# Two attention layers over 32 batches: a new order of work on every engine, with the slots at both ends written out

## The diff under test

The order of the pieces in every engine's `slot` function is new, and so are the order and the banks in `TURNS`. A slot now spans four stages: `live(-1)` marks work for batch `s+1` (its layer 0 key and value projection, its layer 0 query, its first key half), `live(0)` for `s`, `live(1)` for `s-1` and `live(2)` for `s-2`. Layer 0 pieces stand between the softmax pieces, and the output product of a batch is cut into quarters. Slots now run from -1 to 33; -1 to 3 and 30 to 33 are written out, and 4 to 29 run in the loop. The work that stood ahead of the slots for batch 0 now stands in slots -1 and 0, and three weight splits (`w1o_high`, `w1o_low`, `more_weights` with its VectorE part) hang on pieces of batch 0. `k_high` waits for the scores that read the half it writes, instead of all eight groups. The operations and their shapes are the same, but for the output product's cuts. The lines taken out of the `slot` functions are those shown above, and are left out here.

```diff
-TURNS = [("q_1", -1, 0), ("w1", -2, 1), ("v_0", 0, 1), ("q_2", -1, 0), ("q_3", -1, 0),
-         ("v_1", 0, 0), ("oT", 0, 1), ("oW", 0, 1), ("w0", -1, 1), ("xT", 0, 0), ("q_0", 0, 0)]
+FIRST_SLOT, LAST_SLOT = -1, NB + 1
+LOOP_START, LOOP_END = 4, NB - 2
+
+TURNS = [("w0", -2, 1), ("q_3", -1, 0), ("oT", 0, 1), ("oW", 0, 1), ("v_0", 0, 0), ("xT", 0, 0), ("v_1", 0,
+         1), ("q_0", 0, 0), ("q_1", 0, 1), ("w1", -1, 0), ("q_2", 0, 1)]
...
         def slots(eng, slot):
-            slot(0, 0, 0)
-            slot(1, 1, 1)
-            with eng.Fori(1, NB // 2 - 1) as pair:
-                slot(pair * 2, 0, 2)
-                slot(pair * 2 + 1, 1, 3)
-            slot(NB - 2, 0, NB - 2)
-            slot(NB - 1, 1, NB - 1)
-            slot(NB, 0, NB)
+            for n in range(FIRST_SLOT, LOOP_START):
+                slot(n, n % 2, n)
+            with eng.Fori(LOOP_START // 2, LOOP_END // 2) as pair:
+                slot(pair * 2, 0, LOOP_START)
+                slot(pair * 2 + 1, 1, LOOP_START + 1)
+            for n in range(LOOP_END, LAST_SLOT + 1):
+                slot(n, n % 2, n)
...
                 wait(sp, kv_done, 1, c, 1)
                 wait_near(sp, c - 2, u)
                 sp.dma_start(kv_table[u][PAD:PAD + CTX, :], kv0[:, :]).then_inc(kv_out[u], 16)
+                if first(c):
+                    sp.wait_ge(small_split, 4)
+                    load_weight(w1o_stage, w1o, w1o_in)
...
             def slot(s, u, kind):
...
+                live = lambda stage: 0 <= kind - stage < NB
+                if live(2):
                     store(s - 2)
...
+                if live(-1):
                     store_kv(s + 1, 1 - u)
...
+                if 0 <= kind - 0 < NB - 2:
+                    next_inputs(s, u)
             slots(sp, slot)
...
                 pool.tensor_tensor(xT_lo[:, :, :], xT_in[u][:, :, :], xT_hi[:, :, :].bitcast(F32),
                                    ALU.subtract).then_inc(xT_done, 1)
             def row_numbers(c, u):
+                if first(c):
+                    pool.wait_ge(idx_steps, 2)
                 pool.tensor_copy(row_now[u][:, :], first_row[:, bass.ds(c, 1), :].rearrange("p b t -> p (b t)")).then_inc(row_copied, 1)
...
                 pool.tensor_tensor(ms1_eps[:, :], ms1[:, :], eps1[:, :], ALU.add).then_inc(ms1_eps_done, 1)
                 wait(pool, ms1_eps_done, 1, c, 1)
                 pool.tensor_tensor(rs1[:, :], ms1_eps[:, :], half[:, 0:2], ALU.pow).then_inc(rs1_done, 1)
+                if first(c):
+                    w1o_low()
...
             def slot(s, u, kind):
...
+                live = lambda stage: 0 <= kind - stage < NB
+                if live(0):
+                    rows_ready(s, u)
+                if live(2):
+                    normalise(s - 2, 3)
+                if live(0):
+                    gather_rows(u)
+                if live(2):
+                    normalise(s - 2, 4)
+                if live(0):
+                    split_xT(s, u)
+                if live(1):
+                    root1(s - 1)
+                if live(2):
+                    normalise(s - 2, 5)
+                    normalise(s - 2, 6)
+                    normalise(s - 2, 7)
+                if live(-1):
                     split_ctxT(s + 1, 1 - u)
...
+                if live(1):
+                    normalise(s - 1, 0)
+                if live(-1):
+                    root0(s + 1, 1 - u)
+                if live(1):
+                    normalise(s - 1, 1)
+                if live(-1):
                     row_numbers(s + 1, 1 - u)
...
+                if live(1):
+                    normalise(s - 1, 2)
             slots(pool, slot)
...
+
+            def w1o_high():
+                act.wait_ge(w1o_in, 16)
+                act.activation(w1o_hi[:, :, :], w1o_stage, ACT.Copy).then_inc(w1o_hi_done, 1)
...
                     last = act.activation(q0[:, t, :], g_ps[:, t * D:(t + 1) * D], ACT.Copy,
                                           scale=rs[u][:, t:t + 1])
                 last.then_inc(q0_done, 1)
+                if first(c):
+                    more_weights()
...
                 for t in range(TT):
                     last = act.activation(junk[:, 3 + t, :], x1[u][:, t, :], ACT.Square, scale=ROOT, accum_out=ms1[:, t:t + 1])
                 last.then_inc(ms1_done, 1)
+                if first(c):
+                    w1o_high()
...
             def k_high(c, k):
                 wait(act, pe_k, 2, c, k + 1)
-                wait(act, pe_s, NG, c - 1, NG)
+                wait(act, pe_s, NG, c - 1, 4 * k + 4)
...
             act.wait_ge(gamma_scaled, 1)
             small_high(0, w0q_hi[:, :, :], 0)
             act.wait_ge(ms_set, 1)
-            squares(0, 0)
             small_high(1, w0kv_hi[:, :, 0, :], 1)
             small_high(2, w0kv_hi[:, :, 1, :], 1)
             act.wait_ge(w1v_in, 16)
             act.activation(w1v_hi[:, :, :], w1v_stage, ACT.Copy).then_inc(w1v_hi_done, 1)
...
             def slot(s, u, kind):
...
+                live = lambda stage: 0 <= kind - stage < NB
+                if live(2):
+                    exponentials(s - 2, 4)
+                if live(1):
+                    out_high(s - 1)
+                if live(2):
+                    c_high(s - 2, 0)
+                    q_high(s - 2, 3)
+                    pT_copy(s - 2, 2)
+                    exponentials(s - 2, 5)
+                if live(1):
+                    squares1(s - 1, 1 - u)
+                if live(2):
+                    pT_copy(s - 2, 3)
+                if live(1):
+                    v_copy(s - 1, 1 - u, 0)
+                    normed1(s - 1, 1 - u)
+                if live(0):
                     layer0_q(s, u)
...
+                if live(1):
+                    x1T_high(s - 1)
+                if live(2):
+                    exponentials(s - 2, 6)
+                    pT_copy(s - 2, 4)
+                if live(1):
+                    v_copy(s - 1, 1 - u, 1)
+                if live(2):
+                    c_high(s - 2, 1)
+                if live(1):
+                    q_high(s - 1, 0)
+                if live(2):
+                    pT_copy(s - 2, 5)
+                    exponentials(s - 2, 7)
+                if live(1):
+                    k_high(s - 1, 1)
+                    q_high(s - 1, 1)
+                if live(2):
+                    pT_copy(s - 2, 6)
+                if live(1):
+                    exponentials(s - 1, 0)
+                if live(-1):
+                    squares(s + 1, 1 - u)
+                if live(2):
+                    c_high(s - 2, 2)
+                    pT_copy(s - 2, 7)
+                if live(1):
+                    q_high(s - 1, 2)
+                    exponentials(s - 1, 1)
+                if live(2):
+                    c_high(s - 2, 3)
+                if live(1):
+                    pT_copy(s - 1, 0)
+                    exponentials(s - 1, 2)
+                    pT_copy(s - 1, 1)
+                if live(-1):
                     kv_scaled(s + 1, 1 - u)
...
+                if live(1):
+                    exponentials(s - 1, 3)
+                if live(0):
                     k_high(s, 0)
...
             slots(act, slot)
...
+                if first(c) and t == 0:
+                    small_low(3, w0o_hi[:, :, :], w0o_lo[:, :, :])
+                    w1q_low()
...
             dve.wait_ge(gamma_scaled, 1)
-            xT_high(0, 0)
-            ctxT_high(0, 0)
             small_low(0, w0q_hi[:, :, :], w0q_lo[:, :, :], 0)
             small_low(1, w0kv_hi[:, :, 0, :], w0kv_lo[:, :, 0, :], 1)
             small_low(2, w0kv_hi[:, :, 1, :], w0kv_lo[:, :, 1, :], 1)
...
             def slot(s, u, kind):
...
+                live = lambda stage: 0 <= kind - stage < NB
+                if live(2):
+                    recip(s - 2, 2)
+                if live(1):
+                    pair_sum0(s - 1, 1)
+                    value_sum0(s - 1, 1)
+                if live(0):
+                    xT_high(s, u)
+                if live(2):
+                    recip(s - 2, 3)
+                    recip(s - 2, 4)
+                if live(1):
+                    out_low(s - 1)
+                if live(2):
+                    maxima(s - 2, 5)
+                    q_low(s - 2, 3)
+                if live(1):
+                    residual0(s - 1, 1 - u)
+                    k_low(s - 1, 0)
+                if live(2):
+                    maxima(s - 2, 6)
+                    c_low(s - 2, 0)
+                    recip(s - 2, 5)
+                if live(1):
+                    x1T_low(s - 1)
+                if live(2):
+                    maxima(s - 2, 7)
+                if live(0):
                     key_products0(s, u, 0)
                     key_sums0(s, 0)
...
+                if live(1):
+                    q_low(s - 1, 0)
+                if live(2):
+                    recip(s - 2, 6)
+                if live(0):
```

(258 more changed lines are left out.)

158 lines of the change are left out of this document (removed).

## The program it belongs to

```python
def rmsnorm(x, gamma):
    return x * rsqrt(mean(x * x, -1) + EPS) * gamma

def L0(x, ctx, idx, gamma_q, gamma_kv, Wq, Wk, Wv, Wo):
    q = split(rmsnorm(x, gamma_q) @ Wq.T)               # 16 heads of 16
    kn = rmsnorm(ctx, gamma_kv)
    k, v = split(kn @ Wk.T), split(kn @ Wv.T)
    mask = abs(ctx_pos - idx) <= 1
    w = where(mask, square(relu(q @ k.T / sqrt(16))), 0.0)
    return x + merge(w / maximum(w.sum(-1), 1e-6) @ v) @ Wo.T

def L1(h, ctx, wq, wk, wv, wo, norm_w):
    q = split(rmsnorm(h, norm_w) @ wq)                  # 16 heads of 64
    k, v = split(ctx @ wk), split(ctx @ wv)
    return h + merge(softmax(q @ k.T) @ v) @ wo

out = L1(L0(x, ctx_1024, itok, ...), ctx_1024, ...)
```

## The kernel as it stood

| what | value |
|---|---|
| time, median of 3 runs | 1323.93 us (1321.42 to 1324.82) |
| the profiled execution: its time, its span | 1323.49 us, 1321.6 us |
| TensorE (PE) busy | 1220.9 us (92%) |
| ScalarE (ACT) busy | 932.0 us (71%) |
| VectorE (DVE) busy | 861.8 us (65%) |
| GpSimd (POOL) busy | 489.9 us (37%) |
| chain of work that ended last, by engine | PE 83%, DVE 11%, issue 3%, DMA 1%, ACT 1% |
| DMA | 97.41 MB, 74 GB/s on average |

### Profiler output for the unedited kernel

The page is one execution under the profiler, slowest core; times in us unless marked ns, Lnnn a source line. Parts: engine busy times, 40 slices in busy tenths (PEclk is TensorE's granted clock), DMA queues, the critical chain, the costliest instruction groups (busy, mean ns, idle before and its releaser), DMA issues.

```text
span 1321.6 us, 29147 instructions
## 1 busy us (share of the span) xinstructions
PE 1220.9 (92%) x9280; PEld 1066.1 (81%) x9280; DVE 861.8 (65%) x1618; ACT 932.0 (71%) x3309; POOL 489.9 (37%) x554
## 2 busy tenths in 40 slices
PE   3599999999999999999999999999999999999997
PEld 2578888878888888888888888888888888889876
DVE  4566766667756667766666766666766676766662
ACT  4277677677677777777677677677776778677675
POOL 3244333344334344343344333344333334333322
PEclk8699999999999999999999999999999999999999
DMA  7222122212122222122222122222122221122100
GB/s 266 76 69 71 44 88 79 79 63 66 60 87 80 79 75 65 50 87 79 79 81 65 42 87 80 79 75 76 39 87 79 83 83 63 42 84 87 57 1 17
DMA packets 56019, 97.41 MB, mean 74 GB/s; under 512 B 12652, under 2 KB 43116, under 8 KB 55928
## 3 DMA queue, kind: packets, MB, share of 16 engines
q0 software_dynamic: 9216, 50.34, 11.8%
q1 hardware_dynamic: 46712, 46.21, 11.6%
HBM read 80.25 MB, written 16.28 MB: 73 GB/s over the span
## 4 chain that ended last, share of the span: by engine, by line
PE 83%; DVE 11%; issue 3%; DMA 1%; ACT 1%; POOL 0%; SPq 0%; POOLq 0%; ACTq 0%
PE turn_ps L855 21%; PE turn_ps L991 13%; PE score_ps L855 12%; PE c_ps L975 11%; PE g_ps L917 9%; PE pT_ps L962 7%; PE g_ps L855 7%; DVE prod L642 3%; PE turn_ps L879 2%; DVE q_lo L598 1%; DVE wn L636 1%; DVE neg_max L695 1%; DVE rden L632 1%; DVE rsum L699 1%; DVE w L618 1%
## 5 line engine op out<-in xcount | busy, mean ns | idle before, releaser
L345 POOL TENSOR_TENSOR probs<-probs,rsum 128x480 f32<-128x480 f32 x256 | 252.7, 987 | 735.8 <-DVE rsum L699 735.4
L475 ACT ACTIVATE probs<-score_ps,neg_max 128x120 f32<-128x120 f32 x1024 | 357.1, 375 | 51.5 <-DVE neg_max L695 51.3
L475 ACT ACTIVATION_READ_ACCUMULATOR probs<-score_ps,neg_max 128x1 f32 x1024 | 227.0, 222 | 0.1
L467 ACT ACTIVATE q_hi<-turn_ps 128x512 fp32r<-128x512 f32 x128 | 76.8, 600 | 181.3 <-PE turn_ps L855 181.0
L695 DVE TENSOR_REDUCE neg_max<-score_ps 128x4 f32<-128x480 f32 x256 | 165.6, 647 | 51.6 <-PE score_ps L855 49.4
L962 PE MATMUL pT_ps<-ident,probs 128*120 128x128 f32 x1024 | 159.4, 278 | 35.2 <-ACT pT_sb L485 24.1
L485 ACT ACTIVATE pT_sb<-pT_ps 120x512 f32<-120x512 f32 x256 | 155.1, 606 | 44.8 <-PE pT_ps L962 43.8
L962 PEld LDWEIGHTS pT_ps<-ident,probs 128*120 128x120 f32 x1024 | 111.4, 137 | 78.2 <-POOL probs L345 56.4
L855 PE MATMUL score_ps<-k_hi,q_hi 128*128 128x240 f32 x512 | 151.1, 295 | 21.6 <-DVE q_lo L598 20.1
L975 PE MATMUL c_ps<-pT_sb,v_sb 120*64 120x256 f32 x1024 | 148.8, 414 | 3.5 <-ACT pT_sb L485 1.5
L991 PE MATMUL turn_ps<-w1o_hi,c_hi 128*128 128x256 f32 x512 | 148.9, 291 | 1.9 <-DVE c_lo L598 1.4
(11 more groups left out here) (103 smaller groups left out, 3033.5 us busy)
## 6 DMA issues: line engine op xcount, KB each, us to landing
xT_in<-in_xT SPq DMA_DIRECT2D x32, 256.0 KB, 2.6
x_in<-in_x SPq DMA_DIRECT2D x32, 256.0 KB, 3.3
out<-y SPq DMA_DIRECT2D x32, 256.0 KB, 2.2
kv_table<-kv SPq DMA_DIRECT2D x32, 240.0 KB, 2.4
ctxT_in<-in_ctxT SPq DMA_DIRECT2D x32, 120.0 KB, 2.5
ctx_in<-in_ctx SPq DMA_DIRECT2D x32, 120.0 KB, 3.5
v_sb<-in_w1v SPq DMA_DIRECT2D x1, 1024.0 KB, 7.8
near<-in_w1q SPq DMA_DIRECT2D x1, 1024.0 KB, 10.0
```

Source lines behind the costliest of these rows:

```text
L345: pool.tensor_tensor(p, p, rsum[:, g % 4, :].unsqueeze(2).broadcast_to([P, HG, CTX]), ALU.mult).then_inc(norm_done, 1)
L467: act.activation(q_hi[k % 2][:, :, :].rearrange("p a n -> p (a n)"), turn_ps[BANK[f"q_{k}"]][:, :], ACT.Copy).then_inc(q_hi_done, 1)
L475: last = act.activation(probs[g % 4][:, h, :], score_ps[g % 2][:, h * CTX:(h + 1) * CTX], ACT.Exp, bias=neg_max[:, g % 4, h:h + 1], accum_ ...
```

## A guess before measuring

TensorE was taken to bound the kernel, busy 382.85 of 400 us in the middle. From 1324 us, 30 us less for waits and 7 us more for the head gave 1301 us, range 1270 to 1330.

## On the chip

The edit saved 6.2% of the run time.

The kernel with the change takes 1241.16 us (1239.62 to 1242.30) against 1324.38 us before, a ratio of 0.9375 (95% interval 0.9358 to 0.9393): 6.2% faster, 83 us less. Its profiled span is 1237.8 us against 1321.6 us. Of the 83.8 us by which the span fell, 46.9 us are idle time of TensorE (100.7 us before, 53.8 us after), and 36.9 us are busy time, though the matmul count is the same.

The account below looks back on a forecast made before the run.

Parts of the forecast that it names:

- the cap of 54 us by TensorE's idle time: Steady slots, about 1250 us: filling TensorE's idle time, 17.15 us in 400 (4.3%), can win at most 54 us.
- the gain of about 1 us a slot: Some 30 slots: the new order removes TensorE's three waits, gaining about 1 us each after new waits, 30 us in all.
- The new waits, 0.5 us a slot: First scores of a batch above all, query product only two pieces ahead: new, smaller waits of about 0.5 us a slot.
- The head, 7 us longer: Kernel start: batch 0's xT split stands behind its gather on GpSimd, delaying the first key product; 7 us added.
- The tail left as it is: Kernel end, TensorE busy for 32.16 of 41 us: no change expected.
- The strongest way to a slower kernel: ScalarE or VectorE reach query or x1 pieces late; TensorE waits 2.5 us a slot, not 1.6: 1358 us; slower, chance 0.20.

## Afterwards

### Why the prediction was wrong

The forecast was 1301 us, a gain of 23 us; the kernel took 1241 us, a gain of 83 us. The direction and the place were right, and the size was not.

**Main cause of the outcome.** In the old order TensorE waits three times in each slot, for 0.25, 0.78 and 0.63 us, where neighbours on TensorE need each other's results through the other engines: transposes stand too early for their probabilities, two sets of transposes share one bank, and the scores follow too soon behind their query product. The new order puts other work between such neighbours. The loop's slot fell from 39.57 to 37.12 us, 66.0 us in 27 slots (from batch 1 to batch 28). 16 us of these are a clock that no longer falls: with the waits of the old order only covered by matmuls of no use, its 27 slots became shorter by that much. The other 50 us are put down to the waits, which fell from 1.66 to 0.40 us a slot by their rows, and by more in what they cost (point 2 below).

Two runs show that such neighbours cost this much in the new order too: with transposes 6 and 7 next to each other, the kernel took 1276.77 us, 35.6 us more, and the slot was 1.04 us longer; with scores 5 and 6 next to each other as well, right behind their query product, it took 1333.45 us, and the whole gain was gone, though through a wait at the scores of 1.55 us, longer than the old order's 0.63. The one single move tried in the old order didn't bring the gain: with one value product put into its worst spot, two waits elsewhere came, of 2.49 us a slot together, and the kernel took 1402.26 us. No run has TensorE's new order without that of the other engines, so what theirs add isn't known.

**The step that failed: the cap of 54 us by TensorE's idle time, and with it the gain of about 1 us a slot.** The prediction took 17.15 us of idle time in 400 us as all that could be won, and expected about 1 us of each slot; the loop's slot lost 2.45 us. Idle time fell by 46.9 us in the whole kernel, within the cap, but 36.9 us more came out of what the profile calls busy. The prediction left out two things.

1. *The clock.* The rows showed a mean granted clock of 0.98 in the middle, and the prediction gave it no price. In 12 of 27 loop slots the clock fell to half right behind the three waits, which stand within 3 us, and those slots lasted 40.2 to 40.5 us instead of 39.0. That time counts as busy. With 15 matmuls of no use in each slot's idle spots, all such dips left the loop, and the old kernel took 1305.86 us, 19 us less; its 27 slots gained 15.9 us. The Trainium skill, in "TensorE: Matmul & The Clock Gate", section "A second HAM failure mode: psum-queue depth-cycling", tells of another kernel in which short idles between groups of matmuls made the clock go down and up. The dips in the loop here, 12 behind short waits and none where these were covered, agree with it.
2. *What a wait costs.* The rows of matmuls overlap: one starts every 0.12 us, and its row, whose end is modelled, is 0.28 us long. So the row of a wait leaves out the 0.16 us that the row before it covers: where the old kernel shows a wait of 0.25 us, the starts stand 0.53 us apart in place of 0.12. In the swap of one pair, a wait shown as 0.78 us made the slot 1.04 us longer, 0.26 us more than the row; with two pairs, two waits more cost 0.57 us beyond their rows. Where all of the 0.26 us comes from isn't shown. By this price, an estimate, the three old waits with 1.66 us shown cost 1.66 + 3 x 0.26 = 2.4 us, and the one left, 0.4 + 0.26 = 0.7 us. The difference, 1.8 us, is about what the slots without a clock dip lost: 39.0 - 37.1 = 1.9 us. The rows alone would give 1.3 us.

**The new waits, 0.5 us a slot.** The prediction expected new waits of 0.5 us a slot at the first scores of a batch. The size was right, 0.4 us; the place was not. They stand at the layer 0 query, which waits for GpSimd's split.

**The head, 7 us longer.** This was wrong too: nothing was lost. The first key product of layer 0 did start later, at 37.29 instead of 32.97 us, as its input is split behind the gather, but the first scores started at 61.02 us, as before at 60.99 us. 1.6 of the 4.3 us were left by the end of layer 0, and the half of the keys that had taken 3.46 us at half the clock ahead of the query product no longer stands there. TensorE ran 124 matmul records by then instead of 113, at a mean clock of 0.94 instead of 0.78. The next slot gained 9.4 us more, as 38 matmul records now run at the end instead, where TensorE had idled for 8.7 of 37.9 us.

**The tail left as it is.** Right: from the last batch's first scores to the end it is 37.26 us, before 37.93 us, with 258 matmul records instead of 220.

**The strongest way to a slower kernel** was that ScalarE or VectorE, in the new order, come late to TensorE's inputs. They didn't: TensorE's only repeated wait is the 0.4 us one. Waits of the feared size did come in the run with two pairs of neighbours, 2.56 us a slot at 1333.45 us, but there TensorE's own order brought them.

Sum by the measured terms: 50 us put down to waits and 16 us of clock in the loop, 9.4 us in the first slot, 7.8 us in the last three, and 0.7 us at the end, are 83.9 us.

### What to carry to other kernels

Where one engine sets the pace and waits are short, look at which neighbours in its program need each other through another engine, and put independent work between them. The orders of the engines and of the banks hang together: the single piece that was moved into a hole here opened two others, and the kernel got 5.9% slower. Price such a change by slot times, not by idle time alone: compare a slot with and without a clock dip, and add to each wait what its row leaves out. A mean clock below 1.00 in a steady loop is a cost to be booked: 0.98 stood for 16 us here.

### What the runs showed of the hardware

- TensorE's granted clock fell to half in 12 of 27 slots, behind three waits of at most 0.78 us within 3 us. It did not fall in the loop of the run whose waits of 1.55 and 0.78 us in each slot stood 20 us apart, though its idle time was larger (25.65 against 17.15 us in 400). So the sum of the idle time doesn't decide alone. Nor do the three waits, as the 15 other slots of the old kernel had the same ones without a dip; what does, no run tried.
- With 15 matmuls a slot whose result nobody uses, in the idle spots, the loop had no dip of the clock instead of 12, and the old kernel was 1.3% faster (1305.86 us).
- A wait on TensorE cost more than its row: 1.04 us a slot where the row showed 0.78 us.
